# Keeping the residual rows and their statistics in SBUF over three seams of a two-layer decoder

**Profile.** How to read it: one execution, slowest core, us unless ns; L and a number is a source line. 1 busy time by engine, 2 the same in 40 slices (tenths; PEclk the granted TensorE clock), 3 DMA queues, 4 the chain that set the end, 5 groups by cost and what they waited for, 6 DMA issues and landing times. The chain is left out here.

```text
span 2744.1 us, 40986 instructions
## 1 busy us (share of the span) xinstructions
PE 2211.4 (81%) x12020; PEld 1565.4 (57%) x12020; DVE 1735.8 (63%) x3127; ACT 1215.9 (44%) x1716; POOL 1227.9 (45%) x1090
## 2 busy tenths in 40 slices
PE   6668999957799739699997945599794959599989
PEld 5523333335466417588886835345373736488878
DVE  6558888827466474288885758566335665277755
ACT  2216767732333212278782223245431212288851
POOL 1235333332234345199984146222226133388862
PEclk9859999979899869899998977599997979799999
DMA  5552222127666451434335433434255142556555
GB/s 167 169 194 94 65 63 65 57 83 238 166 178 180 116 198 21 116 130 137 132 102 191 161 135 90 115 99 110 70 179 176 64 172 49 124 189 210 176 178 189
DMA packets 261449, 366.97 MB, mean 134 GB/s; under 512 B 61272, under 2 KB 142456, under 8 KB 257480
## 3 DMA queue, kind: packets, MB, share of 16 engines
q1 hardware_dynamic: 183656, 262.51, 30.8%
q0 software_dynamic: 35424, 81.93, 10.0%
q10 hardware_dynamic: 42240, 20.98, 2.5%
HBM read 360.70 MB, written 117.65 MB: 174 GB/s over the span
## 5 line engine op out<-in xcount | busy, mean ns | idle before, releaser
L1083 DVE TENSOR_REDUCE attn_neg_max<-attn_s_ps 128x1 f32<-128x512 f32 x512 | 323.3, 683 | 90.5 <-PE attn_s_ps L1027 90.0
L990 ACT ACTIVATE attn_probs<-attn_st_ps 128x1024 f32<-128x1024 f32 x256 | 254.4, 1024 | 152.4 <-PE attn_st_ps L1008 151.4
L1027 PE MATMUL attn_s_ps<-attn_k_st,attn_q_st 48*128 48x512 f32 x512 | 208.4, 488 | 53.8 <-DMA attn_k_st<-kT_parts 32.3
L1027 PEld LDWEIGHTS attn_s_ps<-attn_k_st,attn_q_st 48*128 48x128 f32 x512 | 92.7, 200 | 222.7 <-DVE attn_neg_max L1083 173.3
L3013 DVE TENSOR_TENSOR ffn0experts_up_lo<-ffn0experts_up_raw,ffn0experts_up_hi 128x1408 fp32r<-128x1408 f32 x78 | 185.0, 2372 | 40.7 <-ACT ffn0experts_up_hi L2909 40.7
L2902 POOL TENSOR_TENSOR ffn0experts_dn_lo<-ffn0experts_dn_raw,ffn0experts_dn_hi 128x1536 fp32r<-128x1536 f32 x39 | 182.4, 4676 | 28.0 <-ACT ffn0experts_dn_hi L2942 28.0
L1570 DVE CUSTOM_DVE_ANT_0 attn_masked<-attn_s_ps,attn_mask 128x512 f32<-128x512 f32 (+3 forms) x256 | 120.8, 490 | 80.8 <-PE attn_s_ps L1508 78.6
L3013 DVE TENSOR_TENSOR ffn1experts_up_lo<-ffn1experts_up_raw,ffn1experts_up_hi 128x1024 fp32r<-128x1024 f32 x94 | 141.0, 1500 | 45.4 <-ACT ffn1experts_up_hi L2909 45.4
L1008 PE MATMUL attn_st_ps<-attn_q_st,attn_k_st 50*128 50x512 f32 x512 | 161.8, 463 | 3.6 <-DMA attn_q_st<-attn_max_lo 2.6
L2902 POOL TENSOR_TENSOR ffn1experts_dn_lo<-ffn1experts_dn_raw,ffn1experts_dn_hi 128x1024 fp32r<-128x1024 f32 x47 | 133.2, 2835 | 54.6 <-ACT ffn1experts_dn_hi L2942 54.6
L1046 PE MATMUL attn_o_ps<-attn_probs,attn_v 128*32 128x512 f32 x1024 | 143.2, 633 | 0.3
(11 more groups left out here) (575 smaller groups left out, 6832.3 us busy)
## 6 DMA issues: line engine op xcount, KB each, us to landing
ffn0experts_up_raw<-in_w_up SPq DMA_DIRECT2D x39, 1408.0 KB
ffn1experts_up_raw<-in_w_up SPq DMA_DIRECT2D x47, 1024.0 KB
ffn0experts_dn_raw<-in_w_down SPq DMA_DIRECT2D x39, 768.0 KB
ffn1experts_dn_raw<-in_w_down SPq DMA_DIRECT2D x47, 512.0 KB
qT_parts<-qkv_qT_hi ACTq DMA_DIRECT2D x48, 256.0 KB
attn_q_st<-qT_parts SPq DMA_DIRECT2D x128, 96.0 KB
attn_q_st<-qT_parts SPq DMA_DIRECT2D x48, 256.0 KB, 3.6
ffn_y<-ffn1experts_y SPq DMA_DIRECT2D x47, 256.0 KB
```

Of the source, the lines that this page charges most:

```text
L990: act.activation(probs[g][:, :, :], st_ps[g % 2][:, :, :], ACT.Exp, scale=scale).then_inc(exp_ready, 1)
L1027: pe.matmul(s1_ps[BANK[g]][:, :], q_st[p][half, hp, qt * P:(qt + 1) * P], k_st[p][half, :], start=True, stop=True).then_inc(s1_ready, 1)
L1083: dve.tensor_reduce(neg_max[p % 2][:, col:col + 1], s1_ps[BANK[g]][:, :], AX.X, ALU.max, negate=True).then_inc(s1_read, 1)
```

**Starting point.**

| what | value |
|---|---|
| three timed runs, median (lowest to highest) | 2748.57 us (2744.99 to 2761.37) |
| profiled execution, its span | 2745.59 us, 2744.1 us |
| busy share: TensorE, VectorE, ScalarE, GpSimd | 81%, 63%, 44%, 45% |
| DMA traffic | 366.97 MB |
| first layer's query stage: one sine product, the rotary sum, the normalisation on VectorE | 540, 906, 542 ns |
| one bn_stats and one bn_aggr in the second layer's query stage | 684 and 182 ns |
| first normalised tile of the second layer's query, memory and routing stages starts at | 1603.9, 2079.4, 2232.4 us |
| context chunks split for the first batch's scores | 2082.3 us |

**Task.**

```python
# x (4, 512, 512) f32: 2048 rows of 512
x = x + L0_attn(layernorm(x))       # rope, 32 query heads of 16, 8 key heads
x = x + L0_xattn(layernorm(x))      # cross attention, 8 heads
x = x + L0_ffn(layernorm(x))        # top 2 of 8 experts, and a shared one
x = x + L1_attn(layernorm(x))       # ternary weights; q, k: rms norm per head, rope; causal
x = x + L1_xattn(layernorm(x))      # softmax over 512 masked memory rows
x = x + L1_ffn(layernorm(x))        # top 2 of 16 experts, and a shared one

def layernorm(x):
    m, v = mean(x, -1), var(x, -1)
    return (x - m) / sqrt(v + 1e-5)
```

**Patch.**

`Kept` holds two SBUF tiles, the 16 row tiles and their mean and variance. The shared-expert stage of the first mixture, the second output projection and the memory stage write their rows there and make the statistics of each tile right after it (`row_stats`); `KeptAgain` is a second set of statistics over the same rows, which the memory stage updates in place. The following query, memory and routing stages take rows and statistics from there: their loads of x, their bn_stats and bn_aggr are gone, and one square root and one reciprocal serve all 16 tiles. The second projection no longer stores x; the other two stages still do, for later readers. VectorE's code of that projection is written out in full instead of a loop. In the second layer's query stage the normalisation and the rotary sum go from GpSimd back to VectorE, behind the reduction of the squares, and GpSimd keeps the cosine product.

```diff
+class Kept:
+
+
+
+    def __init__(self, nc, ctx, name):
+        self.nc, self.name = nc, name
+        self.x = ctx.enter_context(nc.sbuf_tensor(f"{name}_kept_x", [P, NT, D], F32, side="right"))
+        self.mean_var = ctx.enter_context(nc.sbuf_tensor(f"{name}_kept_mean_var", [P, NT, 2], F32, side="right"))
+
+    def rows(self, t):
+        return self.x[:, t, :]
+
+    def row_stats(self, dve, n, t, stats, ln_step):
+
+        if n >= 2:
+            dve.wait_ge(ln_step, 2 * n - 2)
+        dve.bn_stats(stats[n % 2][:, :], self.rows(t)).then_inc(ln_step, 1)
+        dve.wait_ge(ln_step, 2 * n + 1)
+        dve.bn_aggr(self.mean_var[:, t, :], stats[n % 2][:, :]).then_inc(ln_step, 1)
+
+
+class KeptAgain(Kept):
+
+
+    def __init__(self, nc, ctx, kept, name):
+        self.nc, self.name, self.x = nc, name, kept.x
+        self.mean_var = ctx.enter_context(nc.sbuf_tensor(f"{name}_kept_mean_var", [P, NT, 2], F32, side="right"))
+
+
...
         cos = sb("cos", [P, NT, half])
         sin = sb("sin", [P, NT, 2, half])
-        x = sb("x", [P, NT, D])
+        x = kept.x if kept else sb("x", [P, NT, D])
         stats = [sb(f"stats{p}", [P, 6]) for p in range(2)]
-        mean_var = sb("mean_var", [P, NT, 2])
+        mean_var = kept.mean_var if kept else sb("mean_var", [P, NT, 2])
         var_eps = sb("var_eps", [P, NT])
         std = sb("std", [P, NT])
...
         def _(dve):
-            for t in range(NTB):
-                tile_stats(dve, t, t, x, x_loaded, stats, mean_var, ln_step)
-            tiles_var(dve, NTB, slice(0, NTB), mean_var, var_eps, ln_step, var_ready)
-            def turned(t, q):
-                src = qkv[q][:, 0:NQK].rearrange("p (h a f) -> p h a f", a=2, f=half)
-                rot = q_sin[:, :].rearrange("p (h a f) -> p h a f", a=2, f=half)
-                dve.wait_ge(qkv_ready, t + 1)
-                if t > 0:
-                    dve.wait_ge(q_sum_ready if rms else q_rot_ready, t)
-                for a in range(2):
-                    dve.tensor_tensor(rot[:, :, a, :], src[:, :, 1 - a, :],
-                                      sin[:, bass.ds(t, 1), a, :].to_broadcast([P, HQK, half]),
-                                      ALU.mult).then_inc(rope_step, 1)
-
-            def next_stats(t):
-                if t + NTB < NT:
-                    tile_stats(dve, t + NTB, t + NTB, x, x_loaded, stats, mean_var, ln_step)
-                    if t % NTB == NTB - 1:
-                        tiles_var(dve, t + NTB + 1, slice(t + 1, t + NTB + 1), mean_var, var_eps, ln_step, var_ready)
+            if kept:
+                dve.tensor_scalar(var_eps[:, :], mean_var[:, :, 1], LN_EPS, None, ALU.add).then_inc(var_ready, 1)
+            else:
+                for t in range(NTB):
+                    tile_stats(dve, t, t, x, x_loaded, stats, mean_var, ln_step)
+                tiles_var(dve, NTB, slice(0, NTB), mean_var, var_eps, ln_step, var_ready)
+            ROPE = 3 if rms else 2
...
                 if st.live(3):
                     t, q = st.item(3), st.slot(3)
+                    src = qkv[q][:, 0:NQK].rearrange("p (h a f) -> p h a f", a=2, f=half)
+                    rot = q_sin[:, :].rearrange("p (h a f) -> p h a f", a=2, f=half)
+                    dve.wait_ge(qkv_ready, t + 1)
+                    if not st.first(3):
+                        dve.wait_ge(q_rot_ready, t)
+                    for a in range(2):
+                        dve.tensor_tensor(rot[:, :, a, :], src[:, :, 1 - a, :],
+                                          sin[:, bass.ds(t, 1), a, :].to_broadcast([P, HQK, half]),
+                                          ALU.mult).then_inc(rope_step, 1)
+                    dve.wait_ge(rope_step, ROPE * t + 2)
+                    dve.wait_ge(q_cos_ready, t + 1)
+                    if st.reused(3):
+                        dve.wait_ge(qT_ps_ready, t - 1)
                     if not rms:
-                        turned(t, q)
-                        dve.wait_ge(rope_step, 2 * t + 2)
-                        dve.wait_ge(q_cos_ready, t + 1)
-                        if st.reused(3):
-                            dve.wait_ge(qT_ps_ready, t - 1)
                         dve.tensor_tensor(q_rot[q][:, :], q_cos[q][:, :], q_sin[:, :], ALU.add).then_inc(q_rot_ready, 1)
                     else:
+                        dve.tensor_tensor(q_cos[q][:, :], q_cos[q][:, :], q_sin[:, :], ALU.add).then_inc(rope_step, 1)
                         dve.wait_ge(head_rms_ready, t + 1)
                         dve.reciprocal(head_scale[:, :], head_rms[q][:, :]).then_inc(rms_step, 1)
                         dve.wait_ge(rms_step, 3 * t + 2)
                         dve.tensor_tensor(head_scale[:, :], head_scale[:, :], head_gain[:, :], ALU.mult).then_inc(rms_step, 1)
                         dve.wait_ge(rms_step, 3 * t + 3)
-                        dve.wait_ge(q_sum_ready, t + 1)
-                        if st.reused(3):
-                            dve.wait_ge(qT_ps_ready, t - 1)
+                        dve.wait_ge(rope_step, ROPE * t + 3)
                         dve.tensor_tensor(q_rot[q][:, :].rearrange("p (h f) -> p h f", f=hd),
                                           q_cos[q][:, :].rearrange("p (h f) -> p h f", f=hd),
                                           head_scale[:, :].rearrange("p (h o) -> p h o", o=1).to_broadcast([P, HQK, hd]),
                                           ALU.mult).then_inc(q_rot_ready, 1)
                 if st.live(0):
                     t, q = st.item(0), st.slot(0)
-                    if not rms:
-                        if t % NTB == 0:
-                            tiles_rstd(dve, t // NTB, slice(t, t + NTB), std, rstd, std_ready, rstd_ready)
-                        if st.reused(0):
-                            dve.wait_ge(x_ps_ready, t - 1)
-                        dve.tensor_scalar(xn[q][:, :], x[:, bass.ds(t, 1), :].rearrange("p o d -> p (o d)"), mean_var[:, bass.ds(t, 1), 0],
-                                          rstd[:, bass.ds(t, 1)], ALU.subtract, ALU.mult).then_inc(xn_ready, 1)
-                        next_stats(t)
+                    if t % GROUP == 0:
+                        tiles_rstd(dve, t // GROUP, slice(t, t + GROUP), std, rstd, std_ready, rstd_ready)
+                    if st.reused(0):
+                        dve.wait_ge(x_ps_ready, t - 1)
+                    dve.tensor_scalar(xn[q][:, :], x[:, bass.ds(t, 1), :].rearrange("p o d -> p (o d)"), mean_var[:, bass.ds(t, 1), 0],
+                                      rstd[:, bass.ds(t, 1)], ALU.subtract, ALU.mult).then_inc(xn_ready, 1)
+                    if not kept and t + NTB < NT:
+                        tile_stats(dve, t + NTB, t + NTB, x, x_loaded, stats, mean_var, ln_step)
+                        if t % NTB == NTB - 1:
+                            tiles_var(dve, t + NTB + 1, slice(t + 1, t + NTB + 1), mean_var, var_eps, ln_step, var_ready)
             unrolled(dve, NT, 5, step)
 
         @block.scalar
         def _(act):
-            tiles_std(act, 0, slice(0, NTB), var_eps, std, var_ready, std_ready)
+            tiles_std(act, 0, slice(0, GROUP), var_eps, std, var_ready, std_ready)
             act.wait_ge(w_in, 16)
             act.activation(w_hi[:, :, :], w_raw[:, :, :], ACT.Copy).then_inc(w_hi_ready, 1)
 
             def step(st):
-                if st.live(0) and st.item(0) % NTB == 0 and not st.first(0):
+                if st.live(0) and st.item(0) % GROUP == 0 and not st.first(0):
                     t = st.item(0)
                     tiles_std(act, t // NTB, slice(t, t + NTB), var_eps, std, var_ready, std_ready)
...
-                    t, q = st.item(0), st.slot(0)
-                    pool.wait_ge(rstd_ready, t // NTB + 1)
-                    if st.reused(0):
-                        pool.wait_ge(x_ps_ready, t - 1)
-                    pool.tensor_scalar(xn[q][:, :], x[:, t, :], mean_var[:, t, 0:1], rstd[:, t:t + 1],
-                                       ALU.subtract, ALU.mult).then_inc(xn_ready, 1)
-                if rms and st.live(3):
-                    t, q = st.item(3), st.slot(3)
-                    pool.wait_ge(rope_step, 2 * t + 2)
-                    pool.wait_ge(q_cos_ready, t + 1)
-                    pool.tensor_tensor(q_cos[q][:, :], q_cos[q][:, :], q_sin[:, :], ALU.add).then_inc(q_sum_ready, 1)
-            unrolled(pool, NT, 5, step)
+            pipeline(pool, NT, 5, step)
...
-            for p in range(NS):
-                sp.wait_ge(stored[p], 16 * (NT // NS))
+            if not kept:
+                for p in range(NS):
+                    sp.wait_ge(stored[p], 16 * (NT // NS))
...
                     dve.wait_ge(x_loaded[p], 16 * st.uses(1))
-                    if st.reused(1):
+                    if st.reused(1) and not kept:
                         dve.wait_ge(stored[p], 16 * (st.uses(1) - 1))
                         if xn_out:
                             dve.wait_ge(xn_ready, t - NS + 1)
                     if rms:
```

(141 more changed lines are left out.)

38 lines of the change are left out of this document (15 added, 23 removed).

**After the run.** New time over old: 0.9883, so faster.

The changed kernel takes 2716.98 us (median of four runs; 2710.97 to 2729.18) against 2748.2 us for the kernel before, also four runs: a ratio of 0.9883, 95% interval 0.9835 to 0.9931. Its profiled execution spans 2718.8 us, 25.3 us less than before. DMA traffic falls from 366.97 to 350.19 MB, four passes over the 4.19 MB of rows (three loads, one store). TensorE and VectorE do about as much as before: 2216.6 us busy for 2211.4, and 1744.2 for 1735.8.

A forecast was written before the change was run, and what follows sets the result against it. The prediction held that no single engine bounds the kernel, each seam and stage having its own limit; it summed the stages' gains and the shared stage's +3 to -33 us, so 2716 us, range 2700 to 2736.

The forecast's parts named there:

- Query stage, forecast -13: Second layer's query stage: -11 us from a faster pace per tile and -2 at the stage's start.
- VectorE and GpSimd hold each other up: Second layer's query stage: with work moved off GpSimd, VectorE's operations shorten and its waits for GpSimd go.
- The pace per tile: Second layer's query stage: about 6.5 us per tile for 7.2, so -11 us.
- The weights did still hold the first product: Start of the second layer's query stage: -2 us, where the weight load still holds the first product.
- Memory stage, forecast -11: Second layer's memory stage: waits before the first two normalised tiles go and scores start earlier, -11 us.
- The step that scores can start once the first two of a batch's context pieces are split: Second layer's memory stage: scores start once the first context chunks are split, near 2082.5 instead of 2093.5, -11 us.
- Output projection, forecast -1: Second layer's output projection: it ends without its last store, -1 us.
- Shared stage, forecast +3: First mixture's shared stage: 16 added statistics, 14 us of VectorE, mostly fit beside busy TensorE; +3 us at the tail.
- Routing, forecast -11: Second layer's routing stage: -5 us ahead of its first tile, -6 more from twelve statistics gone from a busy stretch.
- The constants: Routing stage's start: a load and four statistics go ahead of the first tile, -5 us; the constants then hold it.
- The pace of the tiles: Routing stage: twelve statistics of 0.87 us leave a stretch where VectorE is busy 33 of 42 us, -6 us.

**Why the prediction came out near, with its terms off.**

- **The total.** 2716 us was forecast, 2717.0 measured (before 2748.2). That they agree to 1 us is luck. The five stages that the change touches took 677.5 us before and 653.0 after: -24.5 in the profiled executions, where -33 was forecast; gains and losses were both larger than forecast, and partly cancelled. All other stages, which the change leaves alone, differ by up to 17.6 us from one profiled execution to the next.
- **The main cause of the gain.** Two things carry it: two operations per tile went from GpSimd to VectorE in the query stage, and the rows are no longer stored by the projection and loaded by the query, memory and routing stages. With both, and with the statistics still made by the stages that read the rows, the five stages took 654.4 us, which is 23.1 of the 24.5 us. Moving the two operations (and VectorE's sine product behind the reduction of the squares, which was not varied apart from them), with the rows still loaded and their statistics still made in the query stage, took that stage from 153.9 to 143.7 us: -10.2. Rows neither stored nor loaded, with the statistics made by the reader, took projection, memory and routing from 386.1 to 374.3 us: -11.8. These are single profiled executions, and the parts do not simply add up: with rows and statistics kept, putting the two operations back on GpSimd cost the query stage only 4.5 to 6.6 us. Over the first seam alone nothing came of it: with rows and statistics kept there, shared and query stage together took 282.0 us, without 281.4. The third part, making the statistics earlier, moved time between stages: memory gained 12 us by it (148.4 to 136.2) and the projection lost 10.6 (83.1 to 93.7); the query stage gained 5.6 (141.2 to 135.6) and the shared stage lost 7.5 (138.9 to 146.4).
- **Query stage, forecast -13, measured -18.3.** The mechanism was right, that VectorE and GpSimd hold each other up: beside three GpSimd operations per tile VectorE's sine product averaged 829 ns, beside one 525 to 567 ns, whether or not the stage had statistics. The operation that it met is GpSimd's cosine product, which stayed there: eight of 32 sine products in the kernel before, one in the changed one started while it ran, took 1.8 to 1.9 us and ended 0.35 us after it; the others took 476 to 494 ns. Whether the two operations fewer on GpSimd or VectorE's new order keeps them apart was not tried. Two terms were mis-sized. The pace per tile, from one tile's last VectorE product (the scaled sum) to the next, fell by 0.92 us (7.80 to 6.88), where 0.7 was forecast, from 7.2; and the first scaled sum came 4.9 us earlier (28.7 to 23.8 us into the stage), not 2. The weights did still hold the first product, but without the row load ahead of them they were there 2.9 us sooner (6.9 us into the stage, 9.8 before).
- **Memory stage, forecast -11, measured -17.2.** The step that scores can start once the first two of a batch's context pieces are split failed: TensorE waited until all four were done (5.36 us for the last), as the program has it wait, so the scores start 6.6 us earlier, not 11. The larger part was overlooked: the tiles from the fifth on share one square root, and it waited for the statistics of twelve tiles, which VectorE made three at a time between the first tiles. Without them in the stage TensorE worked 20.00 of 20 us around the fifth tile; before it was 14.08, and with kept rows and the statistics still made there, 12.80. The forecast counted only the wait for loading rows.
- **Output projection, forecast -1, measured +8.2.** This step failed outright: only the dropped store was counted, and the 16 statistics that come into the stage were left out. VectorE had time for them (busy 23.8 of 45 us with them), but 0.87 us of them per tile stood ahead of the product that ScalarE, GpSimd and TensorE wait for, and that product came 0.9 us later. TensorE's granted clock was 0.83 over 45 us of the stage, 1.00 before. With the same statistics one place later it was 1.00 and the stage took 84.3 us. The place is thus shown to be the cause; why a later product brings the clock down is not.
- **Shared stage, forecast +3, measured +8.9.** The forecast took VectorE's 15.67 busy of 20 us as room in which the 16 statistics mostly fit; that failed. The statistics stand ahead of operations that TensorE needs: its waits for the low half of the hidden rows went from one to seven and from 5.6 to 11.5 us. Without the 16 statistics the stage took 137.7 us, with them 143.8 and 143.9 us in two other kernels, so the cost lies between 6 and 9 us. Whether their place or their work costs it here was not tried.
- **Routing, forecast -11, measured -6.1.** The constants did take the place of the rows at the start, as forecast, but held it (VectorE waited 8.2 us for them) so that the first tile is normalised 10.4 us into the stage (11.7 before), not 5 us sooner. The pace of the tiles rose as forecast (last tile 34 us behind the first, 40.5 before). Four profiled executions with the early statistics spread from 136.7 to 141.1 us, so this term is the least certain.

**What to carry to other kernels.**

Work that moves off one stage's path has to be priced in the stage that it moves to, by what stands behind it in the engine's order, not by that engine's free time: the same 16 statistics cost the projection 9 to 11 us ahead of the product that others wait for, and 1 us behind it. When several parts of a change point the same way, measure the stages with each part alone: here statistics made by the writer and by the reader gave nearly the same total of the five stages (653.0 and 654.4 us), because what one stage gained by them others lost. Early statistics were worth something only in the right place: with those of the projection behind the product, the five stages took 641.9 us in the one execution profiled.

**What the runs showed of the hardware that was not expected.**

- TensorE's clock fell between its two levels with hardly an idle moment in the records. In the changed projection it was busy 8.95 of 9 us in the stretch in which the clock fell (0.83 there), and it then stood at 0.50 of full speed, 1.2 GHz, from 2021.6 to 2031.8 us, and twice more for 3.4 us each. It fell in all three kernels that have the statistics ahead of the product, in none of the other three. What exactly the clock follows here, these traces do not show; the ends of TensorE's operations are modelled. The stretch in which it fell:

```profile
2015.60:2024.60 9.00, 8.95 (x46) 6.93 (x45) 4.90 (x12) 2.71 (x6) 2.60 (x3) 0.83 0.47 138
```

- GpSimd's work lengthened some VectorE operations and left others alone. Beside three GpSimd operations per tile the sine product averaged 829 ns for 525, through eight of 32 that took 1.86 to 1.88 us behind a cosine product that GpSimd had begun first, while the reduction of the squares (806 and 813 ns) and the subtraction that reads PSUM (692 and 689 ns) did not change. The Trainium skill, page "SBUF — State Buffer", section "Who interferes with whom", says that a VectorE instruction with two SBUF inputs contends with a GpSimd instruction that reads SBUF, and one with at most one SBUF input outside the two-port modes does not. The trace agrees: the sine product reads two SBUF tiles, the reduction and the subtraction one.
- The normalisation on VectorE reads one SBUF tile and yet averaged 853 ns in the changed query stage, against 542 in the first layer's stage of the kernel before. Twelve of its 16 took 534 to 545 ns. The other four, 1760 to 1881 ns, coincide with GpSimd's cosine product, and each ended 0.28 us after it. In the memory stage the first three, 2.24, 2.33 and 1.79 us, ended 0.28 us after a subtraction of GpSimd that had begun before them. Whether the normalisation runs in one of the two-port modes, which the rule leaves out, no run here shows.
